# A gated state-space layer and an MLP on 8 cores: pairs of heads mixed two at a time, and a head with its modulation vectors made by output columns

## The diff under test

There are three parts.

- The 16 pairs form 9 steps: (0), (1,2), (3,4), ..., (13,14), (15). In a step of two pairs the transposes, the scores, the state products and the mixing products of both stand together, with the same instructions of PE as before; the five projections of the first following pair are spread between these groups and those of the second follow in a row, and then both output products. Buffers for it: four of `cum_b`, `xT`, `gate`, `c_dec` (in space of `e_hT`), three of the output weights; PSUM banks 2 to 5 hold two pairs side by side. Some DVE and ACT instructions cover two pairs in one.
- The head: `sa` and `ca` are loaded and multiplied by blocks of 128 output columns, so that PE makes columns at once (16 blocks of 128x128 weights as the stationary side for one column of `cc` each vector), with no rows, no copies of them and no second product. The weights B and X of pair 0 are loaded between these blocks. Projections of k-tiles of pair 0 start as their parts of h come, and its halo is projected ahead of C.
- The sums of gamma and beta rows and the low part of the output weights of pair 0 on DVE (`gamma_sum(0)`, `beta_sum(0)`, `out_low(0)`) leave the head and are done in the first step.

```diff
-GA_AT, GB_AT = KT + 1, 2 * KT + 1
+GA_AT, GB_AT = KT, 2 * KT + 1
+GROUPS = ((0,),) + tuple((n, n + 1) for n in range(1, PAIRS - 1, 2)) + ((PAIRS - 1,),)
...
-            for v in (SA, CA):
-                for k in range(KT):
-                    sp.dma_start(w_mod_sb[v][:, k, :], w_mod[v, :, k, :]).then_inc(wmod_first[v * KT + k], 16)
+            load_first_mod(0)
+            load_first_mod(1)
+            load_first(B_)
+            load_first_mod(2)
+            load_first(X_)
+            load_first_mod(3)
             sp.dma_start(w_dec[:], w_decay).then_inc(dec_loaded, 16)
-            for k in range(KT):
-                part = slice(k * E, (k + 1) * E)
-                sp.dma_start(w_raw[0][:, part], w_blocks[0, :, part]).then_inc(raw_pieces[k], 16)
+            load_first(C_)
+            load_first(Z_)
...
+            def first_mod(m):
+                for half in range(2):
+                    pe.wait_ge(wmod_first[2 * m + half], 16)
+                    for k in range(half * KT // 2, (half + 1) * KT // 2):
+                        for v in (SA, CA):
+                            ins = nc.tensor.matmul(ps[4 + m][:, v:v + 1], lhsT=w_mod_columns[m][:, k, v, :],
+                                                   rhs=cc[:, 3, k:k + 1], start=k + v == 0, stop=k == KT - 1,
+                                                   skip_group_check=True)
+                ins.then_inc(mod_psum, 1)
...
-            gamma_sum(0)
-            beta_sum(0)
-            out_low(0)
             earlier()
             halo_by_token(0)
             gate_product(0)
...
+            first_high(B_, 0, (0, 1))
+            first_mod(3)
+            first_high(X_, 1, (0, 1))
+            for mat in (B_, X_):
+                first_high(mat, mat, (2,))
+            rates((0, 1, 2))
+            rates((3,)).then_inc(a_psum, 1)
+            for mat in (B_, X_):
+                first_high(mat, mat, (3,))
+            rate_rows()
+            first_low(B_, 0, bT_psum)
+            first_low(X_, 1, xT_psum)
+            project_halo(0)
             pe.wait_ge(bT_ready, 1)
             project(C_, 0, 0, cT_psum)
             decay_columns()
             carry()
-            project_halo(0)
...
+            def step(s, cur, nxt):
+                if not nxt:
+                    last_step(s, cur)
+                    return
+                by_token(s, cur)
+                scores(s, cur)
+                n = nxt[0]
+                project_b(n)
+                project_x(n)
+                state_parts(s, cur)
+                mix_tokens(s, cur)
+                project_c(n)
+                project_halo_of(n)
+                if len(nxt) == 1:
+                    add_states(cur)
+                    project_z(n)
+                else:
+                    project_z(n)
+                    add_states(cur)
+                    for project_one in (project_b, project_x, project_c, project_halo_of, project_z):
+                        project_one(nxt[1])
...
+                for u in cur:
+                    out_product(u)
```

More of the change, by code:

```diff
@@ L112, in adaln_block @@
         end_decay = sb("end_decay", [P, HEADS])
-        dec = [sb(f"dec{i}", [P, 2, OWN]) for i in range(2)]
+        dec = sb("dec", [P, 2, 2, OWN])
         c_dec = [sb(f"c_dec{i}", [P, OWN]) for i in range(2)]
@@ L244, in loads, with out_loads, side, sides @@
             return 16 * (n // 2 + 1)
+        def out_loads(n):
+            return 16 * (n // 3 + 1)
         def cum_loads(n):
-            return 2 * 16 * ((n + 1) // 2)
+            s = STEP_OF[n]
+            return 2 * 16 * sum(len(GROUPS[t]) for t in range(2 - s % 2, s + 1, 2))
+        def side(n):
+            return (n + 1) % 2
+        def sides(group):
+            return slice(side(group[0]), side(group[-1]) + 1)
+        def prepared(s):
+            return tuple(n for n in (*GROUPS[s][-1:], *(GROUPS[s + 1][:1] if s + 1 < STEPS else ()))
+                         if n < PAIRS - 1 or s < STEPS - 1)
         def mixer(step):
-            for u in range(PAIRS - 1):
-                step(u, u + 1)
-            step(PAIRS - 1, None)
+            for s in range(STEPS):
+                step(s, GROUPS[s], GROUPS[s + 1] if s + 1 < STEPS else ())
+        def mod_made(v):
+            return KT + v - 1
         def raw_here(eng, m, piece):
@@ L474, in _ @@
                 nc.gpsimd.memset(t[:], 0.0).then_inc(zeroed, 1)
+            for v in range(2):
+                nc.gpsimd.memset(zero_one[:, v:v + 1], float(v)).then_inc(zeroed, 1)
             def split_low(m, piece):
@@ L510, in _, with step @@
                 split_low(1, piece)
[L512 to L519, removed]
+            def step(s, cur, nxt):
+                m = (nxt or (PAIRS,))[0] + 1
+                for piece in range(3):
+                    split_low(m, piece)
+                if not nxt:
                     pool.wait_ge(s2_ready, 1)
@@ L647, in out_high, with decay_column @@
                     .then_inc(ohi_ready, 1)
+            def decay_column(n):
+                i = side(n)
+                act.wait_ge(cum_loaded[STEP_OF[n] % 2], cum_loads(n))
+                since(act, cdec_ready, n - 1)
+                since(act, state_step, 4 * GROUPS[STEP_OF[n]][0])
+                for a in range(2):
+                    half = slice(HD * a, HD * (a + 1))
+                    ins = nc.scalar.activation(e_cum[i][half, :], cum_b[n % 4][half, a, :], ACT.Exp, scale=-1.0)
+                ins.then_inc(ecum_ready, 1)
@@ new lines, in step @@
+            def step(s, cur, nxt):
+                at = sides(cur)
+                act.wait_ge(tok_psum, s + 1)
+                since(act, mix_psum, s)
+                nc.scalar.copy(x_tok[:, at].rearrange("p j c m -> p (j c m)"), ps[2][:, at.start * OWN:at.stop * OWN])\
+                    .then_inc(xtok_ready, 1)
+                m = (nxt or (PAIRS,))[0] + 1
+                split_high(m, 0)
+                if not nxt:
+                    split_high(m, 1)
+                    act.wait_ge(mod_psum, mod_made(SB))
+                    nc.scalar.copy(mod_sum[SB], ps[0][:]).then_inc(modrow_ready, 1)
+                    split_high(m, 2)
+                    split_high(m, 3)
+                    act.wait_ge(mod_psum, mod_made(CB))
+                    nc.scalar.copy(mod_sum[CB], ps[2][:]).then_inc(modrow_ready, 1)
+                    fetch_table(ACT.Sqrt)
+                    y_high(cur[0])
+                    y_square(cur[0])
+                    return
+                n = nxt[0]
+                out_high(prepared(s)[0])
+                b_columns(n)
+                split_high(m, 1)
+                x_columns(n)
+                split_high(m, 2)
+                c_columns(n)
+                decay_column(n)
+                split_high(m, 3)
+                gate_tanh(n)
+                decay(n)
+                y_high(cur[0])
+                if len(nxt) == 2:
+                    b_columns(nxt[1])
+                if len(cur) == 2:
+                    y_high(cur[1])
+                for u in cur:
+                    y_square(u)
+                out_high(prepared(s)[1])
+                if len(nxt) == 1:
+                    return
+                n, m = nxt[1], nxt[1] + 1
+                x_columns(n)
+                split_high(m, 0)
+                c_columns(n)
+                split_high(m, 1)
+                decay_column(n)
+                split_high(m, 2)
+                decay(n)
+                gate_tanh(n)
+                split_high(m, 3)
@@ L745, in _ @@
             gate_tanh(0)
-            for u in range(PAIRS - 1):
-                step(u, u + 1)
-            step(PAIRS - 1, None)
+            mixer(step)
             act.wait_ge(mrow_psum, 1)
@@ new lines, in mix_scores, with carry_states @@
+            def mix_scores(s, cur):
+                at = sides(cur)
+                dve.wait_ge(scores_psum, s + 1)
+                dve.wait_ge(decay_ready, cur[-1] + 1)
+                for a in range(2):
+                    scores = ps[4 + a][:, at.start * OWN:at.stop * OWN].rearrange("p (j n) -> p j n", n=OWN)
+                    nc.vector.tensor_tensor(dec[:, at, a, :], dec[:, at, a, :], scores, ALU.mult).then_inc(mixed_ready, 1)
+            def carry_states(s, cur):
+                dve.wait_ge(dstate_psum, s + 1)
+                dve.wait_ge(ecum_ready, cur[-1] + 1)
+                since(dve, y_psum, cur[0])
+                for c in range(OC):
+                    since(dve, state_step, 4 * cur[0] + 2 * len(cur) * c)
+                    for u in cur:
+                        i = side(u)
@@ L1053, in step @@
-                if nxt is not None:
-                    halo_by_token(nxt)
-                    gate_product(nxt)
-                if cur is not None and 0 <= cur - GA_AT < KT:
-                    if cur == GA_AT:
-                        dve.wait_ge(mod_psum, GA + 1)
-                    gate_part(cur - GA_AT, gate_a, ps[5], 0)
-                if cur is not None and cur < KT:
```

(160 more changed lines are left out.)

578 lines of the change are left out of this document (220 added, 358 removed).

## What the kernel has to compute

```python
mod = (_silu(L0_c) @ L0_wmod).reshape(L0_c.shape[0], 6, 1, -1)
sa, ca, ga, sb, cb, gb = (mod[:, 0], mod[:, 1], mod[:, 2], mod[:, 3], mod[:, 4], mod[:, 5])
...
h = _layernorm(x, axis=-1) * (1 + ca) + sa
x = x + ga * _L0_attn_ref(h, ...)
h = _layernorm(x, axis=-1) * (1 + cb) + sb
x = x + gb * _L0_ffn_ref(h, ...)
# inside _L0_attn_ref: 32 heads of 64, per token
states = states * dec[:, :, None, None] + xt[..., None] * bt[:, :, None, :]
yt = jnp.einsum('bhpn,bhn->bhp', states, ct) + xt * D
...
y = y * jax.nn.silu(z_t)
y = (y - mu) * jax.lax.rsqrt(var + EPS) * gamma + beta
return y @ W_out.T
```

## The kernel as it stood

| what | value |
|---|---|
| time, median of 3 runs (lowest, highest) | 280.25 us (279.76, 281.1) |
| the profiled execution: span | 277.2 us |
| PE busy | 265.2 us, 96% |
| DVE, POOL, ACT busy | 202.2, 165.9, 151.3 us |
| granted PE clock, mean of the slowest core | 0.997 of full speed |
| PE busy in 5-10, 10-15, 15-20, 20-25 us | 4.65, 4.66, 4.33, 4.24 us |
| DMA share in the same four stretches | 0.99, 1.07, 0.97, 1.02 |
| PE busy in 30-40 us | 9.26 of 10 us |
| PE busy in 40-80, 80-120, 120-160 us | 40.00 of 40 us each |
| DVE busy in the same three stretches | 34.00, 30.91, 32.21 us |
| POOL busy in the same three stretches | 28.50, 28.87, 27.83 us |
| first projection matmul of pair 0 starts | 24.05 us |
| projection of C for pair 0 starts | 27.68 us |

### Profiler output for the unedited kernel

One profiled execution on the slowest core, in us unless ns is written; L12 is line 12 of the kernel. 1 busy time (PEld: TensorE's weight loads), 2 busy tenths in 40 slices (PEclk: granted clock), 3 DMA queues, 4 the chain that ended last, 5 costly groups with the idle time before them and its releaser, 6 DMA issues.

```text
span 277.2 us, 6201 instructions; the slowest of 8 cores (276.1 to 277.3 us)
## 1 busy us (share of the span) xinstructions
PE 265.2 (96%) x2084; PEld 232.7 (84%) x2084; DVE 202.2 (73%) x445; ACT 151.3 (55%) x336; POOL 165.9 (60%) x157
## 2 busy tenths in 40 slices
PE   6979999999999999999999999999999989999991
PEld 6555888989989889898998989989977979998980
DVE  5718688888988878788796776866857955776733
ACT  4426655555555554574655645656575357676620
POOL 7009497595786854859569577495697035435230
PEclk9999999999999999999999999999999999999999
DMA  5998187935446986363542746657416702675002
GB/s 153 214 330 291 36 254 219 290 86 201 135 99 163 220 222 164 70 169 122 169 157 76 219 128 109 167 165 139 112 68 153 208 21 77 170 208 154 4 4 82
DMA packets 15253, 41.76 MB, mean 151 GB/s; under 512 B 1840, under 2 KB 6128, under 8 KB 12912
## 3 DMA queue, kind: packets, MB, share of 16 engines
q1 hardware_dynamic: 15216, 41.30, 54.5%
HBM read 40.74 MB, written 0.56 MB: 149 GB/s over the span
## 4 chain that ended last, share of the span: by engine, by line
PE 89%; DMA 4%; DVE 3%; SPq 1%; issue 1%; ACT 0%; DVEq 0%; ACTq 0%
PE bank L1192 18%; PE bank L1194 16%; PE bank L1193 16%; PE bank L1393 4%; DMA w_mod_sb<-w_mod_dram 4%; PE bank L1467 3%; PE bank L1474 3%; PE bank L1468 3%; PE bank L1430 3%; PE bank L1590 3%; PE bank L1595 3%; PE bank L1592 3%; PE bank L1417 3%; PE bank L1410 2%; PE bank L1199 1%; PE bank L1380 1%
## 5 line engine op out<-in xcount | busy, mean ns | idle before, releaser
L483 POOL TENSOR_TENSOR w_lo<-w_raw,w_hi 128x512 fp32r<-128x512 f32 x84 | 117.6, 1413 | 39.5 <-ACT w_hi L563 36.7
L1192 PE MATMUL bank<-hT_hi,w_hi 128*128 128x256 f32 x308 | 91.3, 296 | 0.0
L1194 PE MATMUL bank<-hT_hi,w_lo 128*128 128x256 f32 x308 | 87.1, 283 | 0.0
L1193 PE MATMUL bank<-hT_lo,w_hi 128*128 128x256 f32 x308 | 87.0, 283 | 0.0
L1192 PEld LDWEIGHTS bank<-hT_hi,w_hi 128*128 128x128 f32 x308 | 58.8, 191 | 5.2 <-issue 2.6
L563 ACT CAST w_hi<-w_raw 128x512 fp32r<-128x512 f32 x96 | 58.6, 620 | 3.5 <-DMA w_raw<-w_blocks_dram 1.8
L1193 PEld LDWEIGHTS bank<-hT_lo,w_hi 128*128 128x128 f32 x308 | 58.7, 191 | 0.6
L1194 PEld LDWEIGHTS bank<-hT_hi,w_lo 128*128 128x128 f32 x308 | 58.7, 190 | 0.0
L499 POOL TENSOR_TENSOR c_dec<-cT,e_cum 128x256 f32<-128x256 f32 x16 | 12.6, 787 | 45.9 <-ACT cT L639 43.4
L974 DVE SCALAR_TENSOR_TENSOR wb_sum<-o_raw,col,wb_sum 128x512 f32<-128x512 f32 x16 | 20.8, 1298 | 0.5
L850 DVE TENSOR_TENSOR w_lo<-w_raw,w_hi 128x512 fp32r<-128x512 f32 x12 | 13.4, 1121 | 8.6 <-ACT w_hi L563 8.6
(11 more groups left out here) (208 smaller groups left out, 558.3 us busy)
## 6 DMA issues: line engine op xcount, KB each, us to landing
w_raw<-w_blocks_dram SPq DMA_DIRECT2D x14, 1024.0 KB, 6.1
w_raw<-w_blocks_dram SPq DMA_DIRECT2D x16, 512.0 KB, 5.1
o_raw<-w_out_dram SPq DMA_DIRECT2D x16, 256.0 KB, 5.6
w_mod_sb<-w_mod_dram SPq DMA_DIRECT2D x4, 1024.0 KB, 10.0
cum_b<-cum_rows_scratch SPq DMA_DIRECT2D x30, 128.0 KB, 8.0
w_mod_sb<-w_mod_dram SPq DMA_DIRECT2D x8, 256.0 KB, 9.3
w_raw<-w_blocks_dram SPq DMA_DIRECT2D x8, 256.0 KB, 8.8
xin<-x_dram SPq DMA_DIRECT2D x3, 256.0 KB, 4.6
```

Source lines behind the costliest of these rows:

```text
L483: nc.gpsimd.tensor_tensor(w_lo[m % 2][:, part], w_raw[m % 2][:, part], w_hi[m % 2][:, part].bitcast(F32), ALU.subtract).then_inc(wlo_pool, 1)
L1192: nc.tensor.matmul(bank, lhsT=hi_l, rhs=hi_r, start=start, stop=False)
L1193: nc.tensor.matmul(bank, lhsT=hi_l, rhs=lo_r, start=False, stop=False)
L1194: return nc.tensor.matmul(bank, lhsT=lo_l, rhs=hi_r, start=False, stop=stop)
```

## On the chip

The kernel now needs 2.3% more time.

The changed kernel takes 286.44 us (median of 4 runs, 284.75 to 287.98) beside 280.38 us of the kernel before (279.76 to 281.1): the ratio is 1.023, with an interval of 1.017 to 1.029. It is slower by 6 us, where 275.2 us was forecast. Measured again on another chip, it took 284.91 us against 280.29 us, a ratio of 1.023 (1.016 to 1.030).

What follows compares the result with a forecast made beforehand. PE was taken to bound the kernel, busy 40.00 of 40 us at full clock. 280.25 - 2.9 (steps) - 2.2 (head) = 275.15 us; predicted 275.2 us, 8 times in 10 between 271.8 and 279.2 us.

Steps and rivals of the forecast that it cites:

- The steps gain 0.45 us for each of seven steps of two pairs: Steps: fewer borders between fp32 matmul groups and projections save 0.45 us per two-pair step, 7 x 0.45 = 3.2 us.
- new waits: Steps: few new PE waits expected, with DVE and POOL less busy than PE; 0.3 us taken off, leaving 2.9 us.
- each result gets one to five projections of time: Steps: each result has one to five projections of time before PE needs it, so few new waits.
- The head gains 1.5 us by its order: Head: B and X loaded ahead of the last block, rows and copies gone, halo projected before C; 1.5 us earlier.
- 0.7 us where DVE's sums leave the chain: Head: 1.8 us of DVE sums and low parts leave the chain before the first transposes; PE's 0.74 us idle goes.
- PE's wait ahead of the first transposes would vanish: End of the head: PE's 0.74 us idle before the first transposes was to go as DVE's chain shortens.
- The second half changes by nothing: Second half of the kernel: forecast to change by nothing.
- The way to a slower kernel: Seven steps: DVE bursts, PE waits 0.9 us each, giving back 6.3 us, 281.5 us; slower by over 0.5%: chance 0.08.

## Looking back

### Why the prediction was wrong

The main cause: in the changed head PE makes the first two modulation vectors by matmuls that move a single column, and behind the first of them its granted clock falls from 1.00 to 0.50 (2.4 to 1.2 GHz) on every core for 10 to 17 us, though PE is never idle there. With 128 columns in the same number of matmuls, and nothing else changed, the clock stays at 1.00 and the first transposes of the steps start at 31.6 us instead of 37.6 us (median of eight cores). With that and PE's late waits filled by extra matmuls, the kernel took 279.55 us beside the changed kernel's 284.91 us; what the wide matmuls alone do to the time of all eight cores is known from one execution, 283.05 us, in which late falls of the clock set the slowest core. Which stage hurts the slowest core differs. In the profiled execution of the changed kernel it lost 7 us in the last step, where its clock fell late (18.05 us, 11.06 us before), and 0.6 us in the head. In the one on the second chip the slowest core had no late fall: its steps started 3.6 us later than the median before (38.4 us, 34.8 us), and the last step took 2.2 us more. The Trainium skill says in "TensorE: Matmul & The Clock Gate", section "What's actually happening", that a gate passes half or all of the clock's pulses by how busy PE has been. The trace agrees on these two levels, 0.50 and 1.00; the share of busy time in the profile, 4.00 of 4 us in the hole, does not show which one holds.

Point by point:

- *The steps gain 0.45 us for each of seven steps of two pairs, because fewer borders between fp32 groups and projections are crossed, and lose 0.3 us to new waits: 2.9 us.* The mechanism was right and larger. From pair 3's transposes to pair 13's the kernel before took 182.35 - 69.27 = 113.1 us and the changed one, on its slowest core, 187.56 - 78.34 = 109.2 us: 0.77 us for each of five steps. PE crosses from a group of fp32 matmuls to projections 15 times there instead of 30, and the same 600 projection matmuls take 73.8 us instead of 75.6 us; the groups themselves gave the rest. The waits were the mis-sized term: 2.2 us alone ahead of the output products of pairs 13 and 14, on all cores, and 0.9 to 1.4 us more in the first two steps (2.3 us on core 1), where I had 0.3 us for all. The step of pairs 13 and 14 prepares one pair only, so between the states and the output products PE has one projection (1.4 us) instead of the five of a full step or the three of the kernel before. I had said that each result gets one to five projections of time, from the steps of two following pairs, and not looked at the last one. Net, the stage gained 0.6 to 1.0 us on cores whose clock held.
- *The head gains 1.5 us by its order and 0.7 us where DVE's sums leave the chain: 2.2 us.* This is the step that failed in sign: it lost 2.8 us (first transposes at 37.6 us, before 34.8 us). The sum counted what work was moved and dropped and had no term for PE's clock: it took the clock of 1.00, which the profile before showed where the modulation vectors were made mostly by matmuls of 256 and 512 columns, to hold for matmuls of a single column only. With the clock kept at 1.00 by the wide matmuls, the head was 3.2 us shorter than before, more than forecast. That PE's wait ahead of the first transposes would vanish was wrong too: it grew from 0.74 to 1.4 us, at either clock. With the halo projected earlier, PE has one projection left (12 matmuls) behind the small matmul for a flag that DVE and PE wait for, where it had two. And the 1.8 us of DVE work that left made DVE's chain from that flag to the halo only 0.8 us shorter (2.6 us before, 1.8 us now), as DVE stands idle for 1.1 us in its place. Between the flag and the halo's copy the program has only the reading of the flag and a branch there; that these take the 1.1 us was not tried.
- *The second half changes by nothing.* The last step took 2.2 us more on every core (13.2 us, before 11.06 us). There DVE now adds the gamma and beta rows of pair 15, which the kernel before did a step earlier, and PE waits 1.2 us for the beta sum and 0.3 to 0.6 us for states. On core 1 the clock fell behind that, and the last step took 18.05 us.
- *The way to a slower kernel: 0.9 us of waits in each of seven steps, 281.5 us.* Waits did come, but in the first two and the last two steps and not in the five between; the clock, which made most of the loss, was not among my ways. The range of 271.8 to 279.2 us had no room for it.

A sum at full clock: 3.2 us from the head and 1.4 us from the steps, less 2.2 us in the last step, is 2.4 us below the kernel before; the cores with the wide matmuls and no fall, at 273.9 to 274.9 us beside 276.1 to 277.3 us, show that. Against that the half clock of the head costs 3.9 to 7.3 us by core, 6.0 us in the medians. The late falls cost about 1 us on three cores of the changed kernel and some 5 us on one, and 2 to 7 us on five cores of the kernel with the wide matmuls.

The late falls hang on waits, but not on one alone. Shrinking the wait of 2.2 us to 0.8 to 1.6 us, by another order on DVE and ACT, left falls on some cores. With 20 matmuls in its place no core of eight fell, in the one profiled execution; with both this wait and that for the beta sum filled none did either. How much of a wait is too much was not measured, and whether a core falls differs from core to core and run to run with the same instructions. The Trainium skill describes in the same page, section "HAM oscillation — how this bites in real kernels", a clock that falls back behind waits for loads. Here the falls came behind waits for DVE and ACT, of 0.6 to 2.2 us.

### What to carry to other kernels

Before work on PE is replaced by cheaper work, look at how much PE moves in each matmul as well as how long it is busy: the clock of everything behind it can halve while the busy share stays full, as it did here, and extra equal columns cost little (1.95 us for 1.84 us). When a loop is regrouped, walk through its first and last step on their own: the step that prepares less work has the least to cover the same chain. With eight cores and the slowest one as the metric, read the clock of every core, as a fall on one is the time of all.

### What the runs showed of the hardware

- PE can be busy without a gap and still drop to half clock: on core 1 it was busy 4.00 of 4 us from 8 to 12 and from 12 to 16 us, and the clock fell to 0.50 at 15 us, behind matmuls of one moved column.
- A matmul of fp32 with 128x128 weights took nearly the same at full clock with 1 as with 128 moved columns, 1.84 and 1.95 us for eight of them.
- The same program falls or not by core: in one execution of the changed kernel the last stage took 13.1 to 13.3 us on seven cores and 18.05 us on the eighth, with the same waits of 1.2 us.
- The two row sums of DVE (128x512) took 0.73 us each in the head of the kernel before, 0.75 and 1.22 us in its late steps, and 1.91 and 1.76 us in the step of pairs 13 and 14 of the kernel with another order on DVE and ACT. POOL works through the weights then; that this is the reason was not tried.
